# Expert attention units: the v projection, the turning of the outputs and a copy change places among the quarters

### Which function is being tuned?

```python
def expert_step(acc, params):
    qw, qb_, kw, kb_, vw, vb_, ow, ob_, g = params
    q = (x @ qw.T + qb_).reshape(B, S, H, Dh).transpose(0, 2, 1, 3)
    k = (x @ kw.T + kb_).reshape(B, S, H, Dh).transpose(0, 2, 1, 3)
    v = (x @ vw.T + vb_).reshape(B, S, H, Dh).transpose(0, 2, 1, 3)
    scores = jnp.einsum('bhqd,bhkd->bhqk', q, k) * scale
    p = jax.nn.softmax(scores, axis=-1)
    o = jnp.einsum('bhqk,bhkd->bhqd', p, v)
    o = o.transpose(0, 2, 1, 3).reshape(B, S, E) @ ow.T + ob_
    return (acc + o * g[..., None], None)
```

### Which lines change?

The v projection of unit u+2 moves on TensorE from the end of the fourth quarter (k = 3) to the third (k = 2), ahead of the turned shifts. ScalarE instead of VectorE copies it out of the bank, at the start of the fourth quarter. The turning of the outputs stays in the second quarter but moves ahead of the values. On VectorE the reciprocal and the gate's product move from the third quarter to the second, and the normalisation stands ahead of the third quarter's first maximum.

```diff
@@ -458,10 +458,24 @@
                     for t in range(NT):
                         mm = pe.transpose(MISC[:, :].bitcast(BF16)[:, t * P:(t + 1) * P], negM[:, 1, t, :], ident_bf[:, :])
                     mm.then_inc(done["ex_max_turned"], 1)
+                if ep and k == 1:
+                    pe.wait_ge(done["ex_o_copied"], 2 * u)
+                    if own:
+                        pe.wait_ge(done["ex_shift_ready"], 2 * u + 2)
+                    if n2:
+                        pe.wait_ge(done["ex_qk_taken"], u + 3)
+                    if u >= 2:
+                        pe.wait_ge(done["ex_added"], u - 1)
+                    for t in range(NT):
+                        for g in range(2):
+                            mm = pe.transpose(MISC[:, (2 * t + g) * P:(2 * t + g + 1) * P], OT[:, g, t * P:(t + 1) * P], ident)
+                    mm.then_inc(done["ex_o_turned"], 1)
                 if ep and k == 3:
                     pe.wait_ge(done["ex_normed"], u)
                     if nx:
                         pe.wait_ge(done["ex_shift_ready"], 2 * u + 3)
+                    if n2:
+                        pe.wait_ge(done["ex_v_taken"], u + 3)
                     for t in range(NT):
                         mm = pe.transpose(MISC[:, t * P:(t + 1) * P], acc[:, t, :], ident)
                     mm.then_inc(done["ex_on_turned"], 1)
@@ -484,27 +498,21 @@
                     for a, (weight, data) in enumerate(A.qk(u + 2)[0:2]):
                         mm = pe.matmul(MISC[:, a * S:(a + 1) * S], weight, data, start=True, stop=True)
                     mm.then_inc(done["ex_qk_projected"], 1)
-                if ep and k == 1:
-                    pe.wait_ge(done["ex_o_copied"], 2 * u)
-                    if own:
-                        pe.wait_ge(done["ex_shift_ready"], 2 * u + 2)
-                    if n2:
-                        pe.wait_ge(done["ex_qk_taken"], u + 3)
-                    if u >= 2:
-                        pe.wait_ge(done["ex_added"], u - 1)
-                    for t in range(NT):
-                        for g in range(2):
-                            mm = pe.transpose(MISC[:, (2 * t + g) * P:(2 * t + g + 1) * P], OT[:, g, t * P:(t + 1) * P], ident)
-                    mm.then_inc(done["ex_o_turned"], 1)
-                if nx and k == 2:
-                    pe.wait_ge(done["ex_max_taken"], 16 * (u + 1) + 8)
+                if k == 2:
                     if n2:
                         pe.wait_ge(done["ex_qk_taken"], u + 3)
                     if ep:
                         pe.wait_ge(done["ex_normed"], u)
-                    pe.wait_ge(done["ex_v_taken"], u + 2)
                     if own:
                         pe.wait_ge(done["ex_shift_ready"], 2 * u + 2)
+                if n2 and k == 2:
+                    for t in range(NT):
+                        mm = pe.matmul(MISC[:, S + t * D:S + (t + 1) * D], A.v(u + 2)[1][:, t * P:(t + 1) * P], A.v(u + 2)[0], start=True, stop=True)
+                    if not nx:
+                        mm.then_inc(done["ex_v_projected"], 1)
+                if nx and k == 2:
+                    pe.wait_ge(done["ex_max_taken"], 16 * (u + 1) + 8)
+                    pe.wait_ge(done["ex_v_taken"], u + 2)
                     for t in range(NT):
                         mm = pe.transpose(MISC[:, :].bitcast(BF16)[:, t * P:(t + 1) * P], negM[:, 0, t, :], ident_bf[:, :])
                     mm.then_inc(done["ex_max_turned"], 1)
@@ -512,15 +520,7 @@
                     pe.wait_ge(done["ex_onT_ready"], u)
                     for t in range(NT):
                         mm = pe.matmul(MISC[:, t * P:(t + 1) * P], onT[:, t * P:(t + 1) * P], A.wo(u - 1), start=True, stop=True)
-                    if not n2:
-                        mm.then_inc(done["ex_projected"], 1)
-                if n2 and k == 3:
-                    if nx:
-                        pe.wait_ge(done["ex_shift_ready"], 2 * u + 3)
-                    pe.wait_ge(done["ex_qk_taken"], u + 3)
-                    for t in range(NT):
-                        mm = pe.matmul(MISC[:, S + t * D:S + (t + 1) * D], A.v(u + 2)[1][:, t * P:(t + 1) * P], A.v(u + 2)[0], start=True, stop=True)
-                    mm.then_inc(done["ex_projected" if ep else "ex_v_projected"], 1)
+                    mm.then_inc(done["ex_projected"], 1)
 
         def unit_pe(pe, A, u):
             ep, own, nx, n2 = A.at(u)
@@ -675,6 +675,14 @@
         def unit_act(act, A, u):
             ep, own, nx, n2 = A.at(u)
             for k in range(4):
+                if n2 and k == 3 and A.masks is None:
+                    if nx:
+                        act.wait_ge(done["ex_shift_ready"], 2 * u + 3)
+                    else:
+                        act.wait_ge(done["ex_v_projected"], u + 3)
+                    if some(u + 2):
+                        act.wait_ge(done["ex_v_placed"], u + 2)
+                    act.activation(Vn, MISC[:, S:2 * S].rearrange("p (t h d) -> p t h d", t=NT, d=8), ACT.Copy).then_inc(done["ex_v_taken"], 1)
                 if own:
                     act.wait_ge(done["ex_scoredT"], 4 * u + k + 1)
                     if some(4 * u + k - 1):
@@ -721,20 +729,12 @@
                 Q = qs[v % 2][:, half, :]
                 dve.tensor_tensor(Q, Q, MISC[:, :].bitcast(BF16)[:, 0:S], ALU.add).then_inc(done["ex_shift_ready"], 1)
 
-            def add_out(v, w):
-
-                if 0 <= v < A.n:
-                    dve.wait_ge(done["ex_projected"], v + 1)
-                    if v >= 1:
-                        dve.wait_ge(done["ex_added"], v)
-                    dst = A.tokens(v)
-                    dve.tensor_tensor(dst, dst, MISC[:, 0:S].rearrange("p (t d) -> p t d", t=NT), ALU.add).then_inc(done["ex_added"], 1)
-                if 0 <= w < A.n:
-                    if not 0 <= v < A.n:
-                        dve.wait_ge(done["ex_v_projected"], w + 1)
-                    if some(w):
-                        dve.wait_ge(done["ex_v_placed"], w)
-                    dve.tensor_copy(Vn, MISC[:, S:2 * S].rearrange("p (t h d) -> p t h d", t=NT, d=8)).then_inc(done["ex_v_taken"], 1)
+            def add_out(v):
+                dve.wait_ge(done["ex_projected"], v + 1)
+                if v >= 1:
+                    dve.wait_ge(done["ex_added"], v)
+                dst = A.tokens(v)
+                dve.tensor_tensor(dst, dst, MISC[:, 0:S].rearrange("p (t d) -> p t d", t=NT), ALU.add).then_inc(done["ex_added"], 1)
 
             T = MISC[:, :].rearrange("p (t i h c) -> p t i h c", t=NT, i=2, c=16)
             r = rden[:, :].rearrange("p (t i h) -> p t i h", t=NT, i=2)
@@ -742,33 +742,32 @@
             steps = 2 * (u - 1)
 
             for k in range(4):
-                if k == 0:
-                    add_out(u - 2, u + 1)
+                if k == 0 and 0 <= u - 2 < A.n:
+                    add_out(u - 2)
+                if k == 3 and nx:
+                    take_shift(0, u + 1)
                 if ep and k == 2:
+                    dve.wait_ge(done["dve_norm_step"], steps + 2)
+                    for t in range(NT):
+                        o = acc[:, t, :].rearrange("p (h i d) -> p i h d", i=2, d=8)
+                        ins = dve.tensor_tensor(o, T[:, t, :, :, 0:8], r[:, t, :, :].unsqueeze(3).broadcast_to([P, 2, 8, 8]), ALU.mult)
+                    ins.then_inc(done["ex_normed"], 1)
+                if nx:
+                    maximum(k, 0)
+                    maximum(k, 1)
+                if own and k == 0:
+                    take_shift(1, u)
+                if ep and k == 1:
                     dve.wait_ge(done["ex_o_turned"], u)
                     dve.reciprocal(rden[:, :].rearrange("p (a h) -> p a h", h=8).unsqueeze(3),
                                    MISC[:, :].rearrange("p (a h c) -> p a h c", h=8, c=16)[:, :, :, 8:9]).then_inc(done["dve_norm_step"], 1)
                     dve.wait_ge(done["dve_norm_step"], steps + 1)
                     dve.tensor_tensor(R, R, A.gate(u - 1).broadcast_to([P, NT, 16]), ALU.mult).then_inc(done["dve_norm_step"], 1)
-                if nx and k == 3:
-                    take_shift(0, u + 1)
-                if nx:
-                    maximum(k, 0)
-                if ep and k == 2:
-                    dve.wait_ge(done["dve_norm_step"], steps + 2)
-                    for t in range(NT):
-                        o = acc[:, t, :].rearrange("p (h i d) -> p i h d", i=2, d=8)
-                        ins = dve.tensor_tensor(o, T[:, t, :, :, 0:8], r[:, t, :, :].unsqueeze(3).broadcast_to([P, 2, 8, 8]), ALU.mult)
-                    ins.then_inc(done["ex_normed"], 1)
-                if nx:
-                    maximum(k, 1)
-                if own and k == 0:
-                    take_shift(1, u)
                 if nx:
                     maximum(k, 2)
                     maximum(k, 3)
             if u == A.n:
-                add_out(u - 1, u + 2)
+                add_out(u - 1)
 
         def unit_dve(dve, A, u):
```

(6 more changed lines are left out.)

### Where does the old version spend its time?

How to read it: one execution, slowest core, us unless ns; L and a number is a source line. 1 busy time by engine, 2 the same in 40 slices (tenths; PEclk the granted TensorE clock), 3 DMA queues, 4 the chain that set the end, 5 groups by cost and what they waited for, 6 DMA issues and landing times.

```text
span 2696.6 us, 58756 instructions
## 1 busy us (share of the span) xinstructions
PE 2349.2 (87%) x24102; PEld 1576.8 (58%) x24102; DVE 1690.8 (63%) x3980; ACT 1139.8 (42%) x1655; POOL 913.9 (34%) x1092
## 2 busy tenths in 40 slices
PE   5767799996899589999999999999786966888999
PEld 4734577775455445555555555555454654555777
DVE  3787355453778578888888887888555556653111
ACT  3024233331233246666666665666443331333343
POOL 0236123332676254444444444444120003320000
PEclk8569899997899779999999999999897977997999
DMA  3025123222010000000000000000000010000000
GB/s 129 1 87 181 57 86 95 70 79 58 27 37 21 4 1 5 2 5 2 5 2 5 5 2 5 2 5 2 1 1 1 1 45 19 2 2 1 1 9 9
DMA packets 71527, 71.91 MB, mean 27 GB/s; under 512 B 51040, under 2 KB 64480, under 8 KB 68832
## 3 DMA queue, kind: packets, MB, share of 16 engines
q1 hardware_dynamic: 68944, 66.36, 7.5%
q10 hardware_dynamic: 2320, 1.79, 0.2%
HBM read 43.90 MB, written 24.25 MB: 25 GB/s over the span
## 4 chain that ended last, share of the span: by engine, by line
PE 48%; DVE 13%; issue 2%; ACT 1%; POOL 1%; DMA 1%; POOLq 0%; SPq 0%; DVEq 0%; PEldq 0%; another core or an unknown queue 0%; ACTq 0%
PE turned L418 8%; PE values L433 7%; DVE negM L715 6%; PE pair L412 5%; PE pair L1639 4%; PE turned L1621 4%; PE misc L485 3%; PE misc L514 1%; PE turned L588 1%; DVE negM L786 1%; PE misc L466 1%; PE misc L522 1%; PE turned L1539 1%; DVE acc L761 1%; PE turned L1351 1%
## 5 line engine op out<-in xcount | busy, mean ns | idle before, releaser
L688 ACT ACTIVATE PX<-turned 128x1024 f32<-128x1024 f32 (+1 forms) x640 | 616.3, 1002 | 567.3 <-PE turned L418 340.0
L715 DVE TENSOR_REDUCE negM<-pair 128x2 bf16<-128x512 f32 x1024 | 668.9, 693 | 167.1 <-PE pair L412 152.9
L418 PE MATMUL turned<-qs,qk 32*128 32x256 f32 x4096 | 352.0, 402 | 21.6 <-ACT PX L688 16.1
L412 PE MATMUL pair<-kf_bf,qk_bf 32*128 32x256 bf16 x2048 | 324.2, 273 | 13.2 <-DVE negM L715 5.7
L418 PEld LDWEIGHTS turned<-qs,qk 32*128 32x128 f32 x4096 | 248.4, 185 | 78.1 <-issue 65.7
L433 PE MATMUL values<-PX,values_of_heads 128*32 128x256 f32 x4096 | 274.4, 385 | 0.2 <-ACT PX L688 0.2
L906 POOL TENSOR_SCALAR qs<-mix,keep 128x256 f32<-128x256 f32 x160 | 149.1, 940 | 342.1 <-PE turned L418 314.4
L925 POOL TENSOR_TENSOR qk_bf<-mix,head_mask 128x1024 bf16<-128x1024 f32 x80 | 154.3, 1928 | 192.8 <-ACT mix L697 128.2
L412 PEld LDWEIGHTS pair<-kf_bf,qk_bf 32*128 32x128 bf16 x2048 | 132.5, 93 | 141.7 <-DVE negM L715 113.0
L908 POOL TENSOR_SCALAR qk<-mix,head_mask,setup_sum 128x256 f32<-128x256 f32 x320 | 173.7, 551 | 0.0
L433 PEld LDWEIGHTS values<-PX,values_of_heads 128*32 128x32 f32 x4096 | 106.9, 109 | 94.0 <-issue 43.1
(11 more groups left out here) (472 smaller groups left out, 4335.6 us busy)
## 6 DMA issues: line engine op xcount, KB each, us to landing
values_of_heads<-relay_on SPq DMA_DIRECT2D x16, 576.0 KB, 4.2
relay_mixed<-mix SPq DMA_DIRECT2D x8, 640.0 KB, 3.0
PX<-relay_mixed SPq DMA_DIRECT2D x8, 640.0 KB, 4.3
relay_on<-late SPq DMA_DIRECT2D x4, 1152.0 KB, 5.2
relay_on<-mix SPq DMA_DIRECT2D x4, 1152.0 KB, 5.2
relay_v<-V64s SPq DMA_DIRECT2D x4, 1040.0 KB, 5.4
relay_v<-late SPq DMA_DIRECT2D x4, 1040.0 KB, 5.4
V64s<-relay_v SPq DMA_DIRECT2D x4, 1040.0 KB, 7.3
```

Of the source, the lines that this page charges most:

```text
L412: mm = pe.matmul(PAIR[:, r % 2, t * S:(t + 1) * S], qm_bf[v % 2][strip(r), ORDER[k], t * P:(t + 1) * P], kf_bf[v % 2][strip(r), :], start= ...
L418: mm = pe.matmul(bank[r][:, t * S:(t + 1) * S], km[u % 2][strip(r), ORDER[k], t * P:(t + 1) * P], qs[u % 2][strip(r), k // 2, :], start=t ...
L688: act.activation(PX[:, slot:slot + 2, 0:cols], ST[half][:, :, 0:cols], ACT.Exp, scale=8 ** -0.5).then_inc(done["ex_exped"], 1)
L715: dve.tensor_reduce(negM[:, k // 2, :, 32 * r + SHIFT_ROW[ORDER[k]]], PAIR[:, r % 2, :].rearrange("p (t s) -> p t s", t=NT), X_AXIS, ALU.m ...
```

### How long did it take before?

| | |
|---|---|
| median of 3 runs | 2700.61 us (2696.01 to 2705.03) |
| profiled execution, its own time / span | 2698.37 us / 2696.6 us |
| TensorE busy (PE) | 2349.2 us, 87% of the span |
| VectorE (DVE) / ScalarE (ACT) / GpSimd (POOL) | 63% / 42% / 34% |
| stretch 1435 to 1502 us, in the expert stage: PE / DVE / ACT / POOL | 65.07 / 55.27 / 42.13 / 31.98 of 67 us |
| granted TensorE clock in that stretch | 1.00 |

### What happened to the run time?

Run time stayed within half a per cent, down by 0.39%.

The changed kernel takes 2692.54 us (median of 11 runs) beside 2704.82 us of the kernel before (11 runs): ratio 0.9961, 95% interval 0.9949 to 0.9973, which is 7.3 to 13.8 us less. Its profiled execution took 2692.84 us, with a span of 2691.0 us; the one of before took 2698.37 us.

A forecast was written before the change was run, and what follows sets the result against it. TensorE was taken as busy nearly all the time in the first and fourth quarters, ScalarE's exponentials as ending the second and third. -0.31 and +0.25 us gave -0.06 us per unit, 4 us in all: 2696 us, range 2670 to 2720.

The forecast's parts named there:

- the multiplication: Expert stage: sixty-four units of 15.00 us make 960 us of the 2,700; -0.06 us per unit makes 4 us in all.
- The account of one unit: Ordinary expert-stage unit of 15.00 us: -0.31 us in the fourth quarter, +0.25 us in the third, -0.06 us together.
- 0.31 us less in the fourth quarter: Fourth quarter: last exponential ends at 1612.90, so with 0.15 us release the next unit starts at 1613.05 instead of 1613.36.
- 0.25 us more in the third: Third quarter: the v projection, issued behind the waiting last score, doesn't fill the hole; the quarter grows by 0.25 us.
- The reading that the later scores would cancel what the maxima gained: Second to third quarter: the reciprocal leaves the maxima's path, but scores about 0.5 us later nearly cancel that.
- the 0.2 us that the forecast named: Third quarter's end: only about 0.2 us of slack before 1609.28 is free for the moved v projection.
- The strongest counter-case: Third quarter: maxima come later, it takes all 0.54 us, 64 x (0.54 - 0.31) us make 2715 us; slower had 0.28.

### Why the prediction's time held, and what it missed

**The main cause of the gain is one that the prediction doesn't name.** The change copies v out sooner, so the one tile with an expert's weights is free sooner, and the next expert's weights are there before q and k are projected with them. Before, the projection waited for that load at all seven changes of expert, which made those units 0.37 to 3.34 us longer than the others, 6.1 us in the profiled execution. After, the waits were gone. With the load alone held back to its old place in the changed kernel, they came back (7.4 us), and the kernel took 0.9993 of the time before (0.9980 to 1.0006) instead of 0.9961. With a second tile for the weights in the old kernel and nothing else, they vanished, and it took 0.9986 (0.9975 to 0.9998). So the gain needs the earlier load. By itself the earlier load took 5.5 us off the stage in the profiled execution, of the 7.0 us that the change took off. In the timed runs it gained 0.5 to 6.8 us, less than the change's 7.3 to 13.8 us, so it is not shown to be the whole of the gain.

**The step that failed is the multiplication.** The prediction read one unit of 15.00 us and took it 64 times, as if all were alike. Seven of them were not. The wait for the load stood in the profile of the kernel before, as 6.6 us of TensorE's weight loads and 4.6 us of its multiplications, each in seven waits. The prediction never asked what the moved copy lets go of.

**The account of one unit was right in kind and near in size.** It forecast 0.31 us less in the fourth quarter, because ScalarE's last exponential ends there; it came to 0.36 us (4.08 to 3.72 us), since the next turned scores followed that exponential after 0.10 us and not 0.15 us, the time that had been taken from other waits. It forecast 0.25 us more in the third, because the moved projection stands behind a score that waits for VectorE's maxima; it came to 0.35 us (3.49 to 3.84 us). The reading that the later scores would cancel what the maxima gained held, since the small jobs behind the third quarter's last score start 3.09 us into the quarter, beside 3.10 us before. But the projection's 0.54 us met only 0.18 us of free time behind them, close to the 0.2 us that the forecast named, and the 0.25 us counted on a little more. So it forecast 0.06 us per unit and 4 us in all; the trace shows 0.01 us and less than 1 us.

**That the maxima hold up the third quarter is shown.** In the changed kernel, turning the outputs earlier pushes the second quarter's last scores back, from 2.30 us after that quarter's start to 2.89 us. The maxima follow, and three scores of the third quarter wait for them, 0.60 us together (one waited 0.38 us before). With the normalisation moved behind that quarter's second maximum, the quarter fell from 3.84 to 3.58 us and the kernel to 0.9935 of the time before (0.9910 to 0.9959, four runs).

**The strongest counter-case** was that the third quarter takes the whole 0.54 us of the moved projection, which would have made 2715 us. It took 0.35 us of it. Without the earlier reload the kernel was where it had been (0.9993), so the forecast of 2696 us held by luck, through a gain of another kind.

**What stays open.** The timed gain is 10.5 us (7.3 to 13.8), the stage shows 7.0 us of it in the two profiled executions. The rest of the program moved by several us either way between them: the stage started 7.2 us later after the change, and what follows it took 5.7 us less. What is left is within such shifts, and no run places it. Part of it may be TensorE's clock: its mean granted clock was 0.918 over the 11 runs of the changed kernel and 0.916 over the 23 runs of the kernel before beside the experiments. Among those 23, a run with 0.001 more took about 1.1 us less, so by my estimate the difference is worth about 2 us; why the clock differed is not known. Another part may be loads that land late. Three of the five traces have one load of eight that took 3.8 to 4.4 us, where the others took 2.2 to 2.7 us. Where such a load was waited for, it cost more than its delay. At the sixth change of expert in the kernel before it came 1.67 us later than at the first, and that unit was 2.97 us longer (18.34 beside 15.37 us): TensorE stood idle for 2.02 us, its granted clock then fell from 1.00 to 0.50, and the quarter after the projection took 4.67 us instead of 3.49 us. With the late load put back one unit took 18.65 us in the same way. How often loads land late in the timed runs was not measured.

### What carries over to other kernels?

Before one iteration is multiplied by their number, read the length of all of them: the few that differ, at the turn of an outer loop, can hold more time than a new order of the inner work can win. When an operation moves earlier, ask what it lets go of, down to the load that refills that buffer. Work moved into a quarter that seems to have slack earns little if it stands behind the wait that made the slack (0.01 us a unit here).

### What did the runs show of the hardware?

The load of 193 KB takes 2.2 to 2.7 us from issue to landing in most cases, and now and then 3.83, 3.89 or 4.41 us, with little other DMA traffic (a mean share of 0.01 in the stage). The Trainium skill, "DMA: Bandwidth & Descriptors", section "Anatomy of one DMA — SWDGE (gpsimd) path", gives a fixed cost of about 2.0 us whatever the size, for loads that GpSimd issues. SyncE issues this one, so the figure is not stated for it; the usual load is near it all the same, and the traces show the late ones besides. The same page, section "Rules for kernel authors", advises to issue a DMA early and wait for it late. Here the trace agrees: with 5.49 us between issue and use nothing waited, with 2.26 us the projection waited at every change.

A long wait went with a fall of TensorE's clock. In the kernel before, the wait of 2.02 us for the late load was followed by the only stretch between the stage's first and last turned scores with a granted clock below 1.00: 0.50, the lower of its two levels (1.2 and 2.4 GHz), in the rows of the stretch from 1664.4 to 1667.0. The same group of eleven multiplications of the turned scores took 1.66 us there and 0.92 us behind the first change's wait of 0.35 us, where the granted clock stayed at 1.00.
